# Second experts: resident split weights, tokens as stationary operand, 28 tiles of 128 rows

### What does this kernel compute?

```python
rh = gelu(x @ rW1 + rb1)
expert_weights, expert_indices = top_k(softmax(rh @ rW2 + rb2), 2)   # of 4 experts
for e in range(4):
    xi = x * token_mask[..., e:e + 1]
    h = gelu(xi @ We1[e] + be1[e])       # 256 -> 1024
    yo = h @ We2[e] + be2[e]             # 1024 -> 256
    out = out + yo * combine_w[..., e:e + 1]
```

### What does the change do?

The weights of all four second experts are loaded in 32 pieces of 512 columns, two in each step of the second attention, into one buffer for each of the two. ScalarE casts each piece and VectorE takes its low part, into tiles that stay on chip (2 x 64 KB a partition). The mask of that attention goes from two buffers to one. The second experts become a function of their own: 28 tiles of 128 rows, the tokens as the stationary operand and the weights as the moving one (512 columns in the first product, 256 in the second), addressed by a register that TensorE reads from the table twice in each tile. The hidden activations are then turned by TensorE, eight 128x128 transposes a tile, and `be1`, which now lies along the free axis, is loaded broadcast to all partitions for each tile and added by VectorE.

In the second attention:

```diff
+        raw = sb("raw", [P, PER_STEP, PIECE])          # PER_STEP = 2, PIECE = 512
@@ sync
+            def load_piece(k):
+                def stage(b):
+                    sp.wait_ge(d_lo, PER_STEP * (b.s - 1) + k + 1 + PER_STEP)
+                    carry(sp, sp_passed)
+                    sp.dma_start(raw[:, k, :], io.w_f1[PER_STEP * b.s + k]).then_inc(ld_raw[k], 16)
+                return stage
-                sp.wait_ge(d_sm, reuse(b.s))
-                sp.dma_start(mask[:, b.u, :], io.mask[b.s].to_broadcast([P, CTX])).then_inc(ld_m[b.u], 16)
+                sp.wait_ge(d_sm, done(b.s - 1))
+                sp.dma_start(mask[:, :], io.mask[b.s].to_broadcast([P, CTX])).then_inc(ld_m, 16)
-            pipeline(sp, [(load_N, 2), (load_T, 4), (load_mask, 3), (store, -1)])
+            pipeline(sp, [(load_N, 2), (load_T, 4), (load_mask, 3), (store, -1)]
+                     + [(load_piece(k), 1) for k in range(PER_STEP)])
@@ scalar
+            def high(k):
+                def stage(b):
+                    act.wait_ge(ld_raw[k], 16 * b.s + 16)
+                    act.copy(keep.w_hi[:, piece(b, k)], raw[:, k, :]).then_inc(a_hi, 1)
+                return stage
-            pipeline(act, [(turned_y, 2), (turned_ex, 0), (turned_z, -2), (query, 2), (attended, 0), (exponent, 1)])
+            pipeline(act, [(turned_y, 2), (turned_ex, 0), (turned_z, -2), (query, 2), (attended, 0), (high(0), 0),
+                           (exponent, 1), (high(1), 0)])
@@ vector
+            def low(k):
+                def stage(b):
+                    dve.wait_ge(a_hi, PER_STEP * b.s + k + 1)
+                    dve.tensor_tensor(keep.w_lo[:, piece(b, k)], raw[:, k, :],
+                                       keep.w_hi[:, piece(b, k)].bitcast(F32), ALU.subtract).then_inc(d_lo, 1)
+                return stage
             pipeline(dve, [(invert, -1), (masked, 1), (residual, -1), (maximum, 1), (stats_x3, -1), (negate, 1),
                            (norm_x2, 3), (aggregate_x3, -1), (combine_first, 4), (combine_second, 4),
-                           (stats_x2, 4), (norm_x3, -1), (aggregate_x2, 4)])
+                           (low(0), -1), (stats_x2, 4), (norm_x3, -1), (aggregate_x2, 4), (low(1), -1)])
```

The second experts, the stages that order the work:

```diff
+def second_experts(nc, io, keep):
+        R = TILE1                                       # 128
+        HALF = FFN // 2                                 # 512
+        def half(b, k):
+            return 2 * b.s + k + 1 + 2 * CREDIT
+        LAST = -1
@@ sync
+            def biases(b):
+                sp.wait_ge(d_u, half(b, LAST - 2))
+                carry(sp, passed)
+                sp.wait_ge(d_y, reuse(b.s))
+                carry(sp, passed)
+                at = bass.ds(b.s, 1) if b.looped else slice(b.s, b.s + 1)
+                e = sp.value_load(keep.tile_expert[0:1, at], min_val=0, max_val=E1 - 1)
+                sp.dma_start(b1[:, b.u, :], io.be1[e].to_broadcast([P, FFN])).then_inc(ld_b[b.u], 16)
+                sp.dma_start(b2[:, b.u, :], io.be2[e].to_broadcast([P, D])).then_inc(ld_b[b.u], 16)
+            pipeline(sp, [(biases, 2), (store, 0)], TILES1)
@@ scalar
+            pipeline(act, [(gelu(0), 1), (gelu(1), 1), (high(0), 1), (high(1), 1)], TILES1)
@@ vector
+            def bias(k):
+                def stage(b):
+                    if k == 0:
+                        dve.wait_ge(ld_b[b.u], 2 * b.loaded)
+                    dve.wait_ge(s_h, half(b, k))
+                    dve.wait_ge(a_g, half(b, k - 2))
+                    dve.tensor_tensor(u[:, k, :], ps_h[k][:, :], b1[:, b.u, k * HALF:(k + 1) * HALF],
+                                      ALU.add).then_inc(d_u, 1)
+                return stage
+            def out(b):
+                dve.wait_ge(s_y, done(b.s))
+                dve.wait_ge(st_y[b.u], b.loaded)
+                dve.tensor_tensor(ys[:, b.u, :], ps_y[b.u][:, 0:D], b2[:, b.u, :], ALU.add).then_inc(d_y, 1)
+            pipeline(dve, [(bias(0), 1), (bias(1), 1), (split_x, 2), (out, 0), (low(0), 1), (low(1), 1)], TILES1)
@@ tensor
+            def hidden(b):
+                e = expert(b)                            # value_load from tile_expert
+                pe.wait_ge(d_x, done(b.s))
+                for k in range(2):
+                    pe.wait_ge(d_u, half(b, k - 2))
+                    todo = []
+                    for c in range(DC):
+                        w = bass.ds(e * WALL + c * FFN + k * HALF, HALF)
+                        x = slice(c * P, (c + 1) * P)
+                        todo += [(x_hi[:, b.u, x], w_hi[:, w]), (x_hi[:, b.u, x], w_lo[:, w]),
+                                 (x_lo[:, b.u, x], w_hi[:, w])]
+                    for n, (l, r) in enumerate(todo):
+                        mm = pe.matmul(ps_h[k][:, :], l, r, start=(n == 0), stop=(n == len(todo) - 1))
+                    mm.then_inc(s_h, 1)
+            pipeline(pe, [(hidden, 1), (turn_x, 2), (output, 0), (turn_h, 1)], TILES1)
```

More of the change, by code:

```diff
@@ L38 @@
 E1 = 4
-ROWS1, SUB1 = 128, 3
-TILE1 = ROWS1 * SUB1
+TILE1 = 128
 TILES1 = (2 * S * B + E1 * (TILE1 - 1)) // TILE1
+FULL1 = -(-S * B // TILE1)
+W1 = DC * FFN
+WALL = W1 + FC * D
+PIECE = WALL // FC
+PER_STEP = E1 * FC // S
 RH = 2 * D
-SUBTILES = max(E0 * SUB0, TILES1 * SUB1)
+SUBTILES = max(E0 * SUB0, TILES1)
 TOPK = 32
@@ L132, in first_cross_attention @@
         rows_sb = sb("rows_a", [1, D])
-        ones = sb("ones_a", [1, P])
+        ones, zeros = sb("ones_a", [1, P]), sb("zeros", [P, P])
         A = sb("A", [P, DC, D])
@@ L241, in _ @@
                 for c in range(DC):
-                    last = act.activation(bcast[:, k, c, :], keep.zeros[:, 0:P], ACT.Identity, bias=col(name, c))
+                    last = act.activation(bcast[:, k, c, :], zeros[:, :], ACT.Identity, bias=col(name, c))
             last.then_inc(fold_in, 1)
@@ L312, in _ @@
             pool.memset(half[:, 0:1], -0.5).then_inc(g_const, 1)
-            pool.memset(keep.zeros[:, :], 0.0).then_inc(g_const, 1)
+            pool.memset(zeros[:, :], 0.0).then_inc(g_const, 1)
             for x in pool_sems:
@@ L882, in route @@
         gone = sb("gone", [P, 2, S])
-        full = sb("full", [P, E, 5])
+        full = sb("full", [P, E, FULL1])
         upto = [sb("upto0", [P, PADE + E]), sb("upto1", [P, PADE + E])]
@@ L888, in route @@
         ones = sb("ones", [P, P])
-        ROWS, SUBS = (ROWS1, SUB1 * TILES1) if second else (ROWS0, SUB0 * E0)
+        ROWS, SUBS = (TILE1, TILES1) if second else (ROWS0, SUB0 * E0)
         steep = sb("steep", [P, 2, S])
@@ L960, in _ @@
             if second:
-                link(dve.tensor_tensor(full[A], by8(run[at][A, PAD + S - 1, :], [B, E, 5]),
-                                       keep.view("thresholds")[A].unsqueeze(1).to_broadcast([B, E, 5]), ALU.is_gt))
+                link(dve.tensor_tensor(full[A], by8(run[at][A, PAD + S - 1, :], [B, E, FULL1]),
+                                       keep.view("thresholds")[A].unsqueeze(1).to_broadcast([B, E, FULL1]), ALU.is_gt))
                 link(dve.tensor_reduce(upto[0][A, PADE:PADE + E], full[A], AX.X, ALU.add))
@@ L1052, in _, with first_experts @@
                 mm.then_inc(folded, 1)
-def expert_tiles(nc, io, keep, second):
-    name = "f1" if second else "f0"
+def first_experts(nc, io, keep):
+    name = "f0"
     with ExitStack() as ctx:
@@ L1068, in expert_tiles @@
         psum = lambda n, w=512: ctx.enter_context(nc.psum_tensor(f"{name}_{n}", [P, w], F32))
-        R, SUB, TILES = (ROWS1, SUB1, TILES1) if second else (ROWS0, SUB0, E0)
+        R, SUB, TILES = ROWS0, SUB0, E0
         N = R * SUB
[L1071 to L1075, removed]
+        tokens, outs = keep.tokens0, keep.outs0
         RING = 4
@@ L1085, in expert_tiles @@
         ys = sb("ys", [P, 2, SUB, D])
-        b1, b2 = sb("b1", [P, 2, FC]), sb("b2", [P, 2, D])
         ps_x = psum("ps_x", 1024)
@@ L1089, in expert_tiles @@
         ps_y = [psum("ps_y0", 1024), psum("ps_y1", 1024)]
-        passed = sem("passed")
-        ld_w, ld_x, ld_b, st_y = ([sem(f"{n}{k}") for k in range(2)] for n in ("ld_w", "ld_x", "ld_b", "st_y"))
+        ld_w, ld_x, st_y = ([sem(f"{n}{k}") for k in range(2)] for n in ("ld_w", "ld_x", "st_y"))
         s_xT, s_h, s_y = pe_sems = [sem(n) for n in ("xT_ps", "h_ps", "y_ps")]
@@ L1115, in _ @@
                 sp.sem_inc(x, 16)
[L1117 to L1123, removed]
             def load_w(b):
                 sp.wait_ge(g_w, upto(b, TWO_BEFORE))
[L1127 to L1134, removed]
+                sp.dma_start(raw[:, b.u, :], io.w_f0[b.s]).then_inc(ld_w[b.u], 16)
             def store(b):
@@ L1139, in store @@
                              ys[0:R, b.u, :, :]).then_inc(st_y[b.u], 16)
[L1141 to L1147, removed]
+            pipeline(sp, [(load_w, 2), (store, -1)], TILES)
             for x in st_y:
@@ L1211, in turned @@
                     src = ps_x[:, 512 * c:512 * c + N]
[L1212 to L1216, removed]
```

(191 more changed lines are left out.)

3 lines of the change are left out of this document (1 added, 2 removed).

### Where does the old version spend its time?

How to read it: one execution, slowest core, us unless ns; L and a number is a source line. 1 busy time by engine, 2 the same in 40 slices (tenths; PEclk the granted TensorE clock), 3 DMA queues, 4 the chain that set the end, 5 groups by cost and what they waited for, 6 DMA issues and landing times. The chain is left out here.

```text
span 1020.0 us, 17769 instructions
## 1 busy us (share of the span) xinstructions
PE 787.8 (77%) x5092; PEld 663.4 (65%) x5092; DVE 609.6 (60%) x1522; ACT 371.7 (36%) x905; POOL 518.6 (51%) x579
## 2 busy tenths in 40 slices
PE   5899985698742899999945889793299999999700
PEld 4678874235531799999943667472199999999700
DVE  0699992595681468566614666207366876877523
ACT  1355552243302444444302334230155546545200
POOL 4244423253504678776415775000368777776176
PEclk9599996556755899999987999795599999999955
DMA  6233323300117234441025676100635354352033
GB/s 182 73 106 105 98 66 33 17 0 21 40 36 241 68 124 133 142 167 52 31 81 148 168 205 191 31 1 1 215 134 194 118 186 169 118 193 65 31 95 98
DMA packets 68119, 106.57 MB, mean 104 GB/s; under 512 B 23821, under 2 KB 55982, under 8 KB 65518
## 3 DMA queue, kind: packets, MB, share of 16 engines
q1 hardware_dynamic: 56538, 89.03, 27.9%
q0 software_dynamic: 9920, 15.43, 6.6%
q10 hardware_dynamic: 1620, 1.64, 0.6%
HBM read 91.47 MB, written 14.55 MB: 104 GB/s over the span
## 5 line engine op out<-in xcount | busy, mean ns | idle before, releaser
L1175 POOL TENSOR_TENSOR f_w_lo<-f_raw,f_w_hi 128x512 fp32r<-128x512 f32 x144 | 217.4, 1520 | 79.1 <-ACT f_w_hi L1204 78.9
L1259 DVE CAST f_h_hi<-f_g 128x384 fp32r<-128x384 f32 (+1 forms) x160 | 95.4, 596 | 120.5 <-ACT f_g L1225 120.1
L1331 PE MATMUL f_ps_y<-f_w_hi,f_h_hi 128*128 128x256 f32 (+1 forms) x544 | 153.7, 283 | 4.5 <-DVE f_h_lo L1261 4.5
L1331 PE MATMUL f_ps_y<-f_w_lo,f_h_hi 128*128 128x256 f32 (+1 forms) x544 | 153.1, 281 | 0.0
L1331 PE MATMUL f_ps_y<-f_w_hi,f_h_lo 128*128 128x256 f32 (+1 forms) x544 | 152.9, 281 | 0.0
L1261 DVE TENSOR_TENSOR f_h_lo<-f_g,f_h_hi 128x384 fp32r<-128x384 f32 (+1 forms) x160 | 127.3, 796 | 5.5
L1313 PE MATMUL f_ps_h<-f_x_hi,f_w_hi 128*128 128x384 f32 (+1 forms) x320 | 118.8, 371 | 14.4 <-DVE f_x_lo L1252 13.4
L1159 POOL DMA_INDIRECT f_xs<-tokens,source x68 | 84.4, 1241 | 87.5 <-issue 43.1
L1313 PE MATMUL f_ps_h<-f_x_lo,f_w_hi 128*128 128x384 f32 (+1 forms) x320 | 115.4, 361 | 0.0
L1313 PE MATMUL f_ps_h<-f_x_hi,f_w_lo 128*128 128x384 f32 (+1 forms) x320 | 115.4, 361 | 0.0
L1331 PEld LDWEIGHTS f_ps_y<-f_w_hi,f_h_hi 128*128 128x128 f32 (+1 forms) x544 | 101.6, 187 | 10.3 <-POOL f_w_lo L1175 4.5
(11 more groups left out here) (239 smaller groups left out, 1553.8 us busy)
## 6 DMA issues: line engine op xcount, KB each, us to landing
f_raw<-in_w_f SPq DMA_DIRECT2D x20, 2048.0 KB, 9.2
ctxT<-in_ctxT SPq DMA_DIRECT2D x16, 361.0 KB, 3.1
e_ctxT<-in_ctxT SPq DMA_DIRECT2D x16, 361.0 KB, 4.5
outs<-f_ys SPq DMA_DIRECT2D x12, 384.0 KB
ctxN<-in_ctx SPq DMA_DIRECT2D x16, 256.0 KB, 2.7
e_ctxN<-in_ctx SPq DMA_DIRECT2D x16, 256.0 KB
outs<-f_ys SPq DMA_DIRECT2D x8, 500.0 KB
e_mask<-in_mask SPq DMA_DIRECT2D x16, 180.5 KB, 4.5
```

Source lines behind the costliest of these rows:

```text
L1175: pool.tensor_tensor(w_lo[:, b.u, c], raw[:, b.u, c], w_hi[:, b.u, c].bitcast(F32), ALU.subtract).then_inc(g_w, 1)
L1259: dve.tensor_copy(h_hi[:, f % RING, :], g[:, f % 2, :]).then_inc(d_hh, 1)
L1331: mm = pe.matmul(ps_y[b.u][0:R, m * D:(m + 1) * D], l, r, start=(f == 0 and k == 0 and m % 2 == 0), stop=(f == FC - 1 and k == 2), skip_gr ...
```

### What were the times without the change?

| | |
|---|---|
| time, median of 3 (lowest, highest) | 1025.23 us (1020.23, 1027.5) |
| the profiled execution: its time, its span | 1022.08 us, 1020.0 us |
| busy: PE, DVE, ACT, POOL | 787.8, 609.6, 371.7, 518.6 us |
| second attention: first and last start of the matmuls on the context | 555.1 and 645.0 us, 16 steps |
| 600 to 620 us, in the second attention: busy PE, DVE, ACT, POOL | 17.00, 14.49, 7.55, 13.51 us |
| the same stretch: DMA share, rate | 0.71, 206 GB/s |
| second experts: first gather issued, last matmuls | 718.32 us, about 965 us |
| 860 to 880 us, in the second experts: busy PE, DVE, ACT, POOL | 19.30, 14.27, 9.97, 16.16 us |
| second experts, first tile: six 128x128 transposes at half clock | 1.54 us |
| second experts: activation table loads, mean | 5 in 12 tiles, 1283 ns |

### What happened to the run time?

The edit cost 1.3% of the run time.

The changed kernel takes 1037.27 us (median of 4, 1034.57 to 1040.66), against 1024.79 us before (median of 4). The ratio is 1.0128 with a 95% interval of 1.0074 to 1.0182: slower by 1.3%. The profiled execution spans 1032.7 us against 1020.0 us.

What follows compares the result with a forecast made beforehand. The second experts were taken as TensorE-bound before, the second attention as having no engine full; after, bias transfers and raw-buffer reloads would set their paces. Gains of 20 us against a 26 us loss gave +6 us: 1031 us, range 998 to 1056.

Steps and rivals of the forecast that it cites:

- the sum: Whole kernel: 20 us gained in the second experts and their start, 26 us lost in the second attention, +6 us.
- The pace of the second experts: Second experts: a bias transfer in every tile, near 7.9 us each; 28 tiles take 221 us, saving some 5 us.
- The start of the experts: Start of the second experts: without wider loading, hidden matmuls begin near 723 us instead of 737.66, 15 us sooner.
- The length of the attention: Second attention: reloading raw buffers makes a step 7.2 us instead of 5.6, so 16 steps lose 26 us.
- The strongest way to the other side: Second experts: biases land in time, TensorE takes 193 us for the tiles; with 6.5 us attention steps, kernel ends at 990 us.

### Why was the prediction right?

The forecast was 1031 us with a range of 998 to 1056, slower by over 1% as the likeliest with a chance of 0.42; 1037.27 us was measured, against 1024.79 before. The direction and the range held, but the loss of 12.5 us is twice the 6 that the sum gave. The main cause is that loading and splitting the weights made the second attention 26.5 us longer, of which 18.1 us came back when 30 of its 32 added transfers were left out. The gain that TensorE's shorter work should have given the second experts was held back by a loop through each tile's bias transfer: with be1's transfer alone issued a tile earlier the kernel took 1005.3 us, 32 us less.

**The pace of the second experts: right, and shown.** TensorE's work for a tile of 128 rows was put at 6.9 us, 193 us for 28 tiles against 227 us before. The forecast then held that VectorE adds the biases of tile n+2, issued after the output of tile n, before it comes to the output of tile n+1, so that a transfer is in every tile, near 7.9 us (its terms, 4.8 for the transfer, 0.7 up to the issue and 2.3 of VectorE, add up to 7.8). The trace has 8.0 us a tile; in the tile followed, one of 8.3 us, it is 0.9 us from an output to the issue, 5.0 from the issue to the sum and 2.4 of VectorE up to the next output. With be1's transfer alone issued a tile earlier, at the same bytes and arithmetic, a tile fell to 6.8 us and the kernel to 1005.3 us, 1.65% under the kernel before. The rival, that TensorE's table reads and register addresses set the pace, was tried in another run, which had constants in their place: 1039.64 us, no gain.

The Trainium skill, in "DMA: Bandwidth & Descriptors", section "Anatomy of one DMA — SWDGE (gpsimd) path", says that a DMA has a fixed cost of about 2.0 us beside bytes/436e9 s, and that semaphore waits happen on the issuing sequencer, before dispatch. For 640 KB that fit gives about 3.5 us as an estimate. The Trainium skill has the fit from transfers on GpSimd's path; here the biases, issued by SP with stores and gathers beside them, took 5.0 us to be used, and the measured time decides. The second statement agrees with the trace: SP stood 135.8 us of 200 in the experts waiting for VectorE's outputs, and the transfer's whole time came after each wait.

**The start of the experts: right in kind, 2 us large.** With the weights on chip the first hidden matmul was to come 15 us sooner. From the first gather to that matmul it is now 6.7 us instead of 19.4, so 12.7 us sooner.

**The length of the attention: the size right, its terms right only in part.** A step was put at 7.2 us instead of 5.6, 26 us in all; it is 7.3 (each is the stage's length over 16), and the stage is 26.5 us longer. But the whole of it was laid on the reload of the raw buffers: a landing of about 5 us, a cast and a subtraction in each step, with both engines in order behind it. The wait is there: over 100 us ScalarE waited 30.0 us for pieces, and TensorE 19.8 us for exponentials that ScalarE computes behind a cast. It was not the whole. With the buffers doubled, so that ScalarE's wait for pieces fell to 2.8 us, 10.0 us of the stage came back in the profiled execution, and 22.4 us of the kernel's median time (now 1014.84 us); the profiled execution was the slowest of four. With 30 of the 32 transfers left out and the casts and subtractions kept, 18.1 us of the stage came back (1015.06 us, one run). So the reload wait is worth at least 10.0 us, the part of the bytes (DMA share 0.77 from 555 to 640 us, against 0.65 without them) lies between nothing and 8 us, and 8.4 us stay although no buffer is loaded again: they go with the added work on ScalarE and VectorE or with the lower granted clock (0.92 against 0.98 before), which no run parts. The landing, too, was put too high: a 256 KB piece took 3.0 us, where about 5 had been read from other transfers. That a sum agrees with the trace does not show its terms; the 26 us came out partly by luck.

**The sum.** -5 for the tiles, -15 for the start and +26 for the attention gave +6; measured were -2.7, -12.7 and +26.7, and 1.5 us more in between: +12.7 us in the span. The loss came out larger because the two gains were each put 2.3 us too high, because the stretch between them took 1.5 us more, and because the attention was put 0.7 us too low.

**The strongest way to the other side** was that the biases land in time. It did not occur in this kernel, but moving that one transfer made it so: the tiles then took TensorE's time, and the kernel was faster even with the long attention.

### What carries over to other kernels?

When an engine works through its stages in a fixed order, follow a buffer's release round through the issue, the landing and every stage that stands between its first reader and the stage that releases it: a two-deep buffer here left 4.2 us of a transfer's 5.0 in the open, because one wait covered two transfers with different last readers. Give each transfer its own semaphore and issue it when its own buffer is free. Work moved into a stage "with no engine full" is not free: here it made the stage 26.5 us longer, 18.1 of them through the transfers, as waiting for a buffer or as bytes, and 8.4 with the added work. And before a split of a loss is read from one profile, compare that execution's time with the others of its kernel: here one of 1020.72 us stood for a median of 1014.84.

### What did the runs show of the hardware that was not expected?

In these runs TensorE's reads of a register from a table showed as time only where TensorE had run out of work. In the changed kernel, where each tile's transposes waited for the gelu, a gap of 0.4 to 0.9 us named "issue" stood before the first hidden matmul, 15.0 us in 25 tiles. With be1's transfer issued earlier, and the same reads and registers in the program, that gap is 0.5 us once in 180 us, and matmuls of 256 columns stay 0.12 us apart. With constants in place of the reads and registers, and the biases as in the changed kernel, the tiles took 212.5 us, against 213.5 to 217.3 us in three runs that had them. So the "issue" row was mostly a result of the stall, not a price of its own. What hides the reads when TensorE has work was not measured.

The granted clock was lower in the longer attention. From 555 to 640 us it was 0.98 before and 0.88 after, between the two levels of 1.2 and 2.4 GHz; TensorE was busy for 73.6 of those 85 us before and for 66.5 after. From 600 to 620 us it was 1.00 before and 0.80 after, with TensorE busy for 17.0 us of the 20 before and 17.1 after. Its matmuls on the context have the same median (275 ns) in both kernels, while the longest went from 422 to 536 ns.
